# A preactivated outlook-attention layer on one core: sixty units per loop turn instead of six

**Profiler page.** How to read it: one execution, slowest core, us unless ns; L and a number is a source line. 1 busy time by engine, 2 the same in 40 slices (tenths; PEclk the granted TensorE clock), 3 DMA queues, 4 the chain that set the end, 5 groups by cost and what they waited for, 6 DMA issues and landing times.

```text
span 5013.0 us, 150328 instructions
## 1 busy us (share of the span) xinstructions
PE 4410.0 (88%) x56848; PEld 3640.3 (73%) x56848; DVE 3715.9 (74%) x6996; ACT 1597.7 (32%) x3334; POOL 2274.7 (45%) x1807
## 2 busy tenths in 40 slices
PE   0002999999999999999999999999999999999998
PEld 0002878888787888778878878888788888788886
DVE  7987767777777777777777877777777777677775
ACT  0001333333333333333333333333333333333332
POOL 0002445545555445454445555554444555444553
PEclk9999999999999999999999999999999999999999
DMA  9785878888888888888888888888888888878886
GB/s 362 307 344 177 233 225 229 231 230 233 229 228 230 233 233 230 228 227 227 227 229 238 232 238 222 229 235 233 228 227 233 230 228 231 229 224 236 231 231 170
DMA packets 1000698, 1179.80 MB, mean 235 GB/s; under 512 B 416580, under 2 KB 863944, under 8 KB 995784
## 3 DMA queue, kind: packets, MB, share of 16 engines
q1 hardware_dynamic: 715400, 607.59, 41.1%
q0 software_dynamic: 110656, 402.70, 24.5%
q10 hardware_dynamic: 174080, 160.50, 14.6%
HBM read 627.02 MB, written 220.18 MB: 169 GB/s over the span
## 4 chain that ended last, share of the span: by engine, by line
PE 83%; DMA 5%; DVE 5%; issue 4%; SPq 2%; DVEq 0%; ACT 0%; POOL 0%; ACTq 0%
PE psv L426 31%; PE psc L468 21%; PE psp L479 18%; PE psl L452 12%; DMA agvg<-in_x 4%; DVE res L617 2%; SPq L231 1%; DMA agvg<-vtok 1%; PE psx L488 1%; DVE slab L617 1%; DVE slab L624 1%; SPq L288 0%; DVE quart L694 0%; DVE agvg L653 0%; DVEq L617 0%
## 5 line engine op out<-in xcount | busy, mean ns | idle before, releaser
L468 PE MATMUL psc<-agvg 126*32 126x78 f32 x40960 | 1163.3, 253 | 104.9 <-issue 92.0
L426 PE MATMUL psv<-wvh,xl 128*128 128x256 f32 (+1 forms) x3072 | 1231.0, 401 | 6.9 <-ACT vtok L562 4.2
L468 PEld LDWEIGHTS psc<-agvg 126*32 126x32 f32 x40960 | 978.5, 113 | 281.2 <-issue 234.0
L369 POOL TENSOR_TENSOR res<-res,pb 128x1024 f32<-128x1024 f32 (+1 forms) x256 | 629.0, 2457 | 1159.7 <-DVE res L726 1141.1
L426 PE MATMUL psv<-wvl,xh 128*128 128x256 f32 (+1 forms) x3072 | 1044.6, 340 | 20.2 <-issue 20.2
L426 PE MATMUL psv<-wvh,xh 128*128 128x256 f32 (+1 forms) x3072 | 1042.7, 339 | 0.0
L479 PE MATMUL psp<-wp,y 128*128 128x256 f32 x4096 | 995.7, 386 | 2.1 <-DVE res L726 2.1
L479 PEld LDWEIGHTS psp<-wp,y 128*128 128x128 f32 x4096 | 756.9, 190 | 149.9 <-issue 45.6
L562 ACT ACTIVATE vtok<-psv,vscale 128x256 f32<-128x256 f32 x768 | 339.4, 476 | 1427.6 <-PE psv L426 811.8
L717 DVE TENSOR_TENSOR y<-psc,y 128x156 f32<-128x156 f32 x1016 | 297.0, 292 | 640.4 <-PE psc L468 639.2
L566 ACT ACTIVATE vtok<-psv,vscale 128x256 f32<-128x256 f32 x768 | 364.5, 475 | 1229.6 <-PE psv L426 1229.4
(11 more groups left out here) (70 smaller groups left out, 4060.6 us busy)
## 6 DMA issues: line engine op xcount, KB each, us to landing
agvg<-in_x SPq DMA_DIRECT2D x32, 4096.0 KB, 12.7
slab<-in_x POOLq DMA_DIRECT2D x256, 512.0 KB, 6.2
xraw<-in_x SPq DMA_DIRECT2D x512, 256.0 KB, 4.8
res<-in_x POOLq DMA_DIRECT2D x254, 512.0 KB, 7.2
out_y<-res POOLq DMA_DIRECT2D x254, 512.0 KB, 4.2
agvg<-vtok ACTq DMA_DIRECT2D x1024, 126.0 KB
agvg<-vtok SPq DMA_DIRECT2D x1024, 126.0 KB
scr_probs<-tl SPq DMA_DIRECT2D x256, 324.0 KB
```

The lines of the kernel that those rows point to most:

```text
L369: nc.gpsimd.tensor_tensor(tile, tile, pb[:].unsqueeze(1).unsqueeze(1).broadcast_to([P, 2, n, C]), ALU.add).then_inc(s_rb, 1)
L426: last = nc.tensor.matmul(psv[:, bank, at * C:(at + n) * C], x_part[:, k, 2 * a + row, first:first + P], w_part[:, a, ki, kj].rearrange("p ...
L468: last = nc.tensor.matmul(psc[part, s % 2, n // 4, 3 * GR * (g - g0):3 * GR * (g - g0 + 1)], vg[0:KP, k, g, n * HD:(n + 1) * HD], probs[:, n],
```

**Timings so far.**

| | before |
|---|---|
| measured, median of 3 | 5011.14 us |
| profiled execution: its time, its span | 5014.58 us, 5013.0 us |
| instructions in the profile | 150328 |
| TensorE matmul busy | 4410.0 us (88%), 56848 instructions |
| TensorE weight load busy | 3640.3 us (73%) |
| VectorE busy | 3715.9 us (74%) |
| ScalarE busy | 1597.7 us (32%) |
| GpSimd busy | 2274.7 us (45%) |
| TensorE's granted clock, mean | 0.989 |
| DMA, mean | 235 GB/s |
| instruction queue q8 | 538 packets, 8.81 MB, 0.7% of the DMA engines' span |

**Computes.**

```python
def _gn(v, G=32, eps=1e-5):          # group norm over h, w and 8 channels
    ...
def conv_ref(x, attn_w, attn_b, conv_w, proj_w, proj_b):   # K=3, S=2, PAD=1, HEADS=8
    pooled = xb.reshape(B, C, h, s, w, s).mean(axis=(3, 5))
    a = a @ attn_w.T + attn_b                     # 648 logits per 2x2 block
    a = jax.nn.softmax(a * scale, axis=-1)        # over 9
    v = jnp.einsum('blpi,poi->blpo', v, Wp)       # v: unfolded 3x3 patches
    o = jnp.einsum('bnlpq,bnlqd->bnlpd', a, v)
    y = _fold(o, (H, W), k, pad, s)               # overlapping patches are summed
    return y @ proj_w.T + proj_b
x = x + conv_ref(_gn(x), ...)
```

**Modification.**

`BODY` goes from 6 to 60, and the loops' turn count is written as `120 // BODY`: twenty turns before, two after, in each of the two loops of each engine. The units, their order and every wait stay as they are. The strides in `lin` and `pairs` follow `BODY`. Each engine's loop body holds ten times the instructions.

```diff
@@ -15,7 +15,7 @@
 AHEAD = 6
-BODY = 6
+BODY = 60
@@ -85,12 +85,12 @@
     for t in range(-AHEAD, 2):
         step(t)
-    with eng.Fori(0, 20) as i:
+    with eng.Fori(0, 120 // BODY) as i:
         for c in range(BODY):
             step(At(i, 2 + c))
     for t in range(122, 130):
         step(t)
-    with eng.Fori(0, 20) as i:
+    with eng.Fori(0, 120 // BODY) as i:
         for c in range(BODY):
             step(At(i, 130 + c))
     for t in range(250, NT + 1):
```

**Estimate beforehand.** The prediction took TensorE to bound both loops: 5011 us less 148 us for 36 jumps plus 10 us for the DMA gives 4873, rounded up to 4875 us, 8 in 10 between 4850 and 4920 us.

**Outcome.** The edit saved 2.7% of the run time.

The changed kernel takes 4872.67 us (median of 4 runs, 4870.0 to 4877.6) against 5007.36 us for the kernel before in the same comparison: 134.7 us less, a ratio of 0.9733 with a 95% interval of [0.9716, 0.975].

A forecast was written before the change was run, and what follows sets the result against it.

The forecast's parts named there:

- TensorE stands still at each jump back of its own loop: Where TensorE's loop turns end: some 2.9 us of idle per jump, 112.2 us over 38 jumps; 36 of these jumps go.
- the gain lies on the path that sets the end: Both loops: TensorE is the chain almost throughout, so the saving at its jumps, 148 us at most, shortens the kernel.
- A forecast from the idle time alone: TensorE's jumps back, counting only the issue gaps: 36 x 2.95 = 106 us saved, the smaller figure beside 148 us.
- The size of a jump: Each jump back of TensorE's loops costs about 4.1 us: some 2.9 us idle, the rest work slowed just after.
- the gain at 148 us at most: Both TensorE loops, from forty turns to four: 36 jumps removed at 4.1 us each, 148 us at most.
- the mean turn of 106.3 us: TensorE's loop: the gaps at 627.65 and 2541.09 us lie 18 turns apart, so a turn takes 106.3 us.
- six quick units of 17.03 us each: Inside a TensorE turn: (1155.45 - 1070.30) / 5 = 17.03 us per unit, so six take 102.2 us.
- The allowance for the DMA: DMA into the combine operands, already last in places, has less time to catch up without pauses: about 10 us lost.
- the forecast of 4875 us: Whole kernel: 5011 - 148 + 10 = 4873 us, rounded up to 4875 us; 8 in 10 between 4850 and 4920 us.
- the rounding: Last step of the forecast for the whole kernel: 4873 us rounded up to 4875 us.
- The strongest way to the other side: Straight code supplied worse: 0.8 us gap in each of TensorE's 240 looped units, 192 us, about 5055 us; slower 0.05.

**Why the prediction was right, and which terms were off.**

**The cause.** The prediction said that TensorE stands still at each jump back of its own loop, that 36 of its 38 jumps go, and that the gain lies on the path that sets the end. That holds: the kernel went from 5007.36 to 4872.67 us. With sixty units on TensorE alone the kernel took 4869.58 us, the full gain; with sixty on the other four engines alone it took 5007.01 us, no gain (ratio 1.0006, interval 0.9987 to 1.0024). The main cause of the 134.7 us is therefore the stall of TensorE at its own jumps to the top of a long body: 3.74 us for each of 36 (the interval of the ratio allows 3.5 to 4.0).

**What the stall is made of.** From the profiles before and after, TensorE's issue gaps fell from 112.2 to 5.8 us and its busy time from 4410.0 to 4375.4 us. About three quarters is standing still (106.4 us), one quarter is work that took less time (34.6 us), and the clock behind the gaps accounts for it: a low clock followed 17 of the 38 jumps before. For instance, after a gap of 3.38 us the granted clock was 0.50, the 1.2 GHz level, and combine plus values products took 4.65 us, where after a gap of 1.34 us it was 1.00 and they took 2.99 us. A forecast from the idle time alone (106 us, so about 4905 us) would have missed that quarter. Taking the price from the length of a turn, as the prediction did, caught it.

**Why a jump stalls.** It is not the jump. Forty short loops added to TensorE, each jumping back over one satisfied wait, left the time at 4872.17 us. It is that the target's code has to be brought in again: removing 36 far jumps took 76 packets from TensorE's instruction queue q8 (538 to 462), about two per jump, while the 40 near jumps added two in all. The moments of the packets say the same. The trace of the kernel before counts one or two packets of q8 close to every one of the 38 gaps; at 33 of them TensorE resumes 2.7 to 3.3 us after the packet, and at the other five, where two packets come within 0.7 us, 3.8 to 4.7 us after the later one. No run changed the fetch alone, so this part rests on the short loops and on the number and the times of the packets. The Trainium skill, "Runtime: NRT & Kernel Launch", section "Instruction fetch mechanics", says that fetching is sequential in blocks of 16 KiB and that a taken branch to a target outside the resident blocks forces a fetch before execution goes on. The packets and the short loops agree with that. The Trainium skill, "Advanced Engine Details and Errata", section "Control Flow Timing", gives a compare-and-branch about 108 ns; 40 of them would be some 4 us, an estimate by that page. The run with the short loops shows none of it in its median, but its runs spread over 7 us (4868.06 to 4875.01), so it neither bears that figure out nor refutes it.

**The size of a jump.** The prediction priced a jump at 4.1 us and the gain at 148 us at most; measured were 3.74 us and 134.7 us. The price was the mean turn of 106.3 us less six quick units of 17.03 us each, from one stretch. In the changed kernel the 2190.58 us from one jump to the next hold 128 units and one jump; less the 3.44 us of its gap and about 1.7 us of slowed work behind it, a unit takes 17.07 us on average. Six of those are 102.4 us, which leaves 3.9 us for a jump; that price, times 36, is 139 us. The two profiled executions differ by 5014.58 - 4870.0 = 144.6 us, and by 139 us without the 5.2 us that lie ahead of the loops. So some 9 us of the 13 us too much come from the choice of quick units. The rest is that the turns were read in a profiled execution that was slower than most: 5014.58 us, where the median is 5007.36 us.

**The allowance for the DMA.** About 10 us were set aside because the DMA into the combine operands would have less time to catch up. Hardly any of it came: TensorE's waits for it went from 12.1 to 14.0 us. The reason given was weak as well: of the 12.1 us only 3.2 lie between 600 and 4900 us, where the loops run, and the rest at the start and the end. So the forecast of 4875 us is 2.3 us from the measured 4872.67 us in part by luck. The jumps' gain was about 11 us too high (148 us against 134.7 + 1.9), some 8 us too much was given back, and the rest is the rounding and the lower median of the kernel before in this comparison (5007.36 us, not 5011).

**The strongest way to the other side** was straight code supplied worse than a short loop, with 0.8 us of gap per unit. Nothing of it came: in the 2170 us between the two jumps TensorE was busy for 2165.9 us at clock 1.00. The other engines' longer bodies needed 227 more packets of code, and with them alone lengthened the time did not move.

**What to carry to other kernels.**

Where the engine that sets the end runs a loop whose body is long, look for "issue" gaps at the same distance as a turn, and take the price of a jump from the turn's length against the straight units, not from the gap alone: the clock may be low behind it. Fewer, longer turns pay that price less often (3.74 us each here), and only that engine's loop needs them: the other four could stay at six units. A short loop that jumps back over a few instructions showed no cost on TensorE.

**What the runs showed beyond that.**

Longer is not better at every step for every engine. With six units per turn VectorE shows no issue pause at its jumps, with twelve it pauses 24 times for 81.3 us in all, up to 5.0 us, at 18 jumps; with sixty it is 9.3 us in 4. The body of six seems to stay at hand and that of twelve not, since 24 packets sufficed for the four engines' code before, against 278 with twelve and 251 with sixty. How many instructions an engine holds was not measured. With twelve units both engines jump at nearly the same time, and in the first loop the chain goes through VectorE five times (at 737.79, 948.08, 1158.18, 1368.65 and 1990.70 us in the profile of the run with twelve). The first of them:

```profile
725.88 2.62 issue
...
730.91 1.54 issue
...
734.77 3.02 issue
737.79 0.10 DVE y L717
```

TensorE waited only 2.9 us for VectorE in the whole run, so this is a cost held back by slack; on a kernel bound by VectorE, doubling a body of this size could make it slower. That was not tried.

The gap at a jump is not constant either: 1.34 us and 3.38 us stand two turns apart in the same loop. The packets of TensorE's instruction queue tell most of it. The gap of 1.34 us starts at 3313.39 us, and a packet is counted 1.6 us before that. Another gap is this:

```profile
2432.14 3.29 issue
2435.43 1.45 PE psc L468 x31
```

Here the packet is counted at 2432.7 us, 0.5 us after the gap's start. In both cases TensorE resumes a nearly fixed time after the packet, 2.95 and 2.75 us, and the gap is the shorter the longer TensorE still has work when the packet comes. So it is at 33 of the 38 jumps. At the other five, the one with 3.38 us among them, two packets come within 0.7 us and the resumption comes later. What makes the packet come earlier or later was not settled.
